# Cross attentions with heads of 16: scores by pairs of heads on row groups, weighted sums on column groups

**Profile.** The page is one execution under the profiler, slowest core; times in us unless marked ns, Lnnn a source line. Parts: engine busy times, 40 slices in busy tenths (PEclk is TensorE's granted clock), DMA queues, the critical chain, the costliest instruction groups (busy, mean ns, idle before and its releaser), DMA issues. The chain is left out here.

```text
span 4391.5 us, 51599 instructions
## 1 busy us (share of the span) xinstructions
PE 3728.9 (85%) x16536; PEld 1938.9 (44%) x16536; DVE 3031.7 (69%) x4136; ACT 2374.2 (54%) x4513; POOL 2115.3 (48%) x2144
## 2 busy tenths in 40 slices
PE   8999999999988678888888878888888768878887
PEld 4444444444444244444444444444444434344442
DVE  5425436364363399999999999999999956464553
ACT  2334323333232477777777677776777636355462
POOL 1003112031030378887788877887888833132130
PEclk9999999999999799999999999999999989999999
DMA  3010000000000533223332233322432110000000
GB/s 148 36 60 1 1 20 1 10 10 1 15 1 0 143 92 87 75 82 94 92 87 73 79 94 87 87 84 79 112 87 80 48 47 1 6 1 7 1 6 5
DMA packets 134299, 224.03 MB, mean 51 GB/s; under 512 B 19152, under 2 KB 118736, under 8 KB 125200
## 3 DMA queue, kind: packets, MB, share of 16 engines
q1 hardware_dynamic: 134032, 220.74, 17.2%
HBM read 190.45 MB, written 30.24 MB: 50 GB/s over the span
## 5 line engine op out<-in xcount | busy, mean ns | idle before, releaser
L2085 POOL TENSOR_TENSOR m_db<-m_u,m_bb 128x512 f32<-128x512 f32 (+1 forms) x1280 | 1465.7, 1165 | 398.4 <-DVE m_hh L2036 395.9
L2036 DVE TENSOR_TENSOR_SCAN m_hh<-psum,m_kept,m_db 128x512 f32<-128x512 f32 (+1 forms) x1024 | 1195.9, 1204 | 24.0 <-ACT psum L1812 23.0
L1812 ACT ACTIVATE psum<-m_dt,m_am 128x512 f32<-128x512 f32 (+1 forms) x1280 | 818.7, 645 | 316.9 <-DVE m_hh L2036 314.0
L1741 PE MATMUL psum<-cst,m_hh 128*128 128x128 f32 x4608 | 651.5, 282 | 318.3 <-DVE m_yt L2051 241.9
L1741 PEld LDWEIGHTS psum<-cst,m_hh 128*128 128x128 f32 x4608 | 522.0, 144 | 727.9 <-DVE m_yt L2051 492.6
L1751 PE MATMUL psum<-m_ys,cst 128*128 128x512 f32 x1024 | 542.0, 611 | 0.0
L2051 DVE SCALAR_TENSOR_TENSOR m_yt<-psum,m_bc,m_yt 128x512 f32<-128x512 f32 x600 | 439.2, 732 | 51.2 <-PE psum L1741 48.8
L798 POOL TENSOR_SCALAR a_pr<-a_pr,a_ri 128x512 f32<-128x512 f32 x256 | 174.7, 695 | 607.9 <-DVE a_ri L612 607.9
L1824 ACT ACTIVATE m_ys<-psum,m_bc 128x512 f32<-128x512 f32 x512 | 346.2, 676 | 32.9 <-PE psum L1741 31.3
L798 POOL TENSOR_SCALAR c_pr<-c_pr,c_ri 128x512 f32<-128x512 f32 x256 | 172.9, 695 | 361.4 <-DVE c_ri L731 361.4
L652 ACT ACTIVATE a_pr<-psum,a_mx 128x512 f32<-128x512 f32 x256 | 173.7, 684 | 267.1 <-DVE a_mx L602 267.1
(11 more groups left out here) (245 smaller groups left out, 5663.8 us busy)
## 6 DMA issues: line engine op xcount, KB each, us to landing
m_bb<-b_rows SPq DMA_DIRECT2D x48, 1024.0 KB, 4.7
m_bb<-b_rows SPq DMA_DIRECT2D x32, 768.0 KB, 4.4
m_xr<-x_line SPq DMA_DIRECT2D x120, 192.0 KB, 4.1
m_xr<-x_line SPq DMA_DIRECT2D x128, 160.0 KB, 3.7
m_xr<-x_line SPq DMA_DIRECT2D x128, 128.0 KB, 3.4
m_xr<-x_line SPq DMA_DIRECT2D x128, 96.0 KB, 3.6
x_line<-m_yg SPq DMA_DIRECT2D x32, 192.0 KB, 3.5
m_wa<-w_in SPq DMA_DIRECT2D x4, 1376.0 KB, 7.4
```

Of the source, the lines that this page charges most:

```text
L1741: mm = nc.tensor.transpose(s[:, e * P:(e + 1) * P], hh[:, (DS * g + n) % HH, e, t * P:(t + 1) * P], ident)
L1812: nc.scalar.activation(bank(DECAY[u % len(DECAY)])[:, 0:w], dt[:, g % 2, e, 0:w], ACT.Exp, scale=am[:, layer_of(g) % 2, e * DS + n:e * DS ...
L2036: nc.vector.tensor_tensor_scan(hh[:, (DS * g + n) % HH, e, 0:w], bank(DECAY[u % len(DECAY)])[:, 0:w], db[:, u % 4, 0:w], kept[:, n, e:e + ...
L2085: nc.gpsimd.tensor_tensor(db[:, u % 4, 0:w], us[:, g % 2, e, 0:w], bb[:, at % 2, n % 4, 0:w], ALU.mult).then_inc(pool_done, pr.pool.step(f ...
```

**Timings so far.**

- time, median of 3: 4389.56 us (4388.86 to 4398.58)
- span of the profiled execution: 4391.5 us
- TensorE busy (its own weight loads apart): 3728.9 us, 85%
- VectorE busy: 3031.7 us, 69%
- ScalarE busy: 2374.2 us, 54%
- GpSimd busy: 2115.3 us, 48%

**Task.**

```
def _mha(q_in, kv_in, wq, bq, wk, bk, wv, bv, wo, bo):   # HEADS 16, HD 16
    q = (q_in @ wq.T + bq).reshape(b, -1, HEADS, HD).transpose(0, 2, 1, 3)
    k = (kv_in @ wk.T + bk).reshape(b, -1, HEADS, HD).transpose(0, 2, 1, 3)
    v = (kv_in @ wv.T + bv).reshape(b, -1, HEADS, HD).transpose(0, 2, 1, 3)
    scores = jnp.einsum('bhqd,bhkd->bhqk', q, k) * HD ** (-0.5)
    p = jax.nn.softmax(scores, axis=-1)
    o = jnp.einsum('bhqk,bhkd->bhqd', p, v)
    ...
    return o @ wo.T + bo
```

**Patch.** In the cross attentions of layers 0 and 3, a unit is now one pair of heads for all 512 queries, and no longer 8 heads for 128 queries. The four units of one group of 128 features are made together: 16 matmuls with 32 rows each, on four row groups, of 128 columns, with one semaphore step after the last. The key matrix shrinks from 512 to 128 columns per group. A value matrix has 32 columns per pair, and the weighted sums are four matmuls of 512 columns on four column groups, each with its own 32 output partitions, not summed. In layer 3 the first group's weighted sums are issued inside the unit loop. Key and value matrices are each made by one VectorE instruction rather than 2 and 8.

```
@@ pe_cross (layer 3) @@
+                def weighted(g):
+                    b, emptied = self.lin.take(f"{name} o {g}", p.dve, f"{name} o {g} out")
+                    if emptied:
+                        pe.wait_ge(*emptied)
+                    pe.wait_ge(act_done, p.act.at(f"{name} flipped {4 * g + 3}"))
+                    for hp in range(4):
+                        mm = nc.tensor.matmul(b[32 * hp:32 * hp + 32, :], vbd[:, g, hp, :], self.pt[:, g, hp, :],
+                                              start=True, stop=True)
+                    mm.then_inc(pe_done, p.pe.step(f"{name} o {g}"))
+
                 for u in range(len(units) + 3):
-                    if u < len(units):
+                    if u < len(units) and wide_heads:
                         scores(u)
+                    if u < len(units) and not wide_heads and u % 4 == 0:
+                        self.pe_narrow_scores(pe, name, u // 4, q, kbd)
                     if u >= 3:
                         flip(u - 3)
                     if beside:
                         beside(u)
-                pe.wait_ge(act_done, p.act.at(f"{name} flipped {len(units) - 1}"))
+                    if not wide_heads and u == 8:
+                        weighted(0)
...
                 else:
-                    for g in range(2):
-                        b, emptied = self.lin.take(f"{name} o {g}", p.dve, f"{name} o {g} out")
-                        if emptied:
-                            pe.wait_ge(*emptied)
-                        for hp in range(4):
-                            mm = nc.tensor.matmul(b, vbd[:, g, hp, :], self.pt[:, g, hp, :],
-                                                  start=hp == 0, stop=hp == 3)
-                        mm.then_inc(pe_done, p.pe.step(f"{name} o {g}"))
+                    weighted(1)
+
+            def pe_narrow_scores(self, pe, name, g, q, kbd):
+                p = self.prog
+                found = [self.scr.take(f"{name} s {4 * g + r}", p.dve, f"{name} shifted {4 * g + r}") for r in range(4)]
+                for _, emptied in found:
+                    if emptied:
+                        pe.wait_ge(*emptied)
+                for qt in range(NT):
+                    for r, (b, _) in enumerate(found):
+                        rows = slice(32 * r, 32 * r + 32)
+                        mm = nc.tensor.matmul(b[:, qt * P:(qt + 1) * P], q[rows, g, qt * P:(qt + 1) * P],
+                                              kbd[rows, g, :], start=True, stop=True)
+                mm.then_inc(pe_done, p.pe.step(f"{name} s of {g}"))
+
+            def narrow_keys(self, kbd, keys):
+                return nc.vector.tensor_tensor(
+                    kbd.rearrange("p g (s k) -> p g s k", s=2),
+                    keys.unsqueeze(2).to_broadcast([P, 2, 2, KEYS]),
+                    cst[:, C_PAR:C_PAR + 2].unsqueeze(1).unsqueeze(3).to_broadcast([P, 2, 2, KEYS]), ALU.mult)
+
+            def narrow_values(self, vbd, values):
+                return nc.vector.tensor_tensor(
+                    vbd.rearrange("p g h (s d) -> p (g h) s d", s=2),
+                    values.rearrange("p (f s d) -> p f s d", s=2, d=16),
+                    cst[:, C_M64:C_M64 + 2].unsqueeze(1).unsqueeze(3).to_broadcast([P, 8, 2, 16]), ALU.mult)
@@ layer 0, TensorE @@
                         for j in range(8):
                             if b is not None:
                                 st.pe_linear(pe, f"{b} l0 up", w0("w1", 2, FF), lns[b % 2], ND, [j], pr.act)
-                            if a is not None:
-                                scores0(a, j)
+                            if a is not None and j in (0, 5):
+                                st.pe_narrow_scores(pe, f"{a} x0", j // 5, q0(a), kbd0(a))
...
                             for g in range(2):
-                                product(f"{a} x0 o {g}", pr.dve, f"{a} x0 o {g} out",
-                                        [(slice(0, T), vbd0(a)[:, g, hp, :], pt0(a)[:, g, hp, :], hp == 0, hp == 3)
-                                         for hp in range(4)])
...
+                                for hp in range(4):
+                                    mm = nc.tensor.matmul(bk[32 * hp:32 * hp + 32, :], vbd0(a)[:, g, hp, :], pt0(a)[:, g, hp, :],
+                                                          start=True, stop=True)
+                                mm.then_inc(pe_done, pr.pe.step(f"{a} x0 o {g}"))
```

More of the change, by code:

```diff
@@ L430, in scores @@
                         pe.wait_ge(*emptied)
[L431 to L436, removed]
+                    for f in range(4):
+                        mm = nc.tensor.matmul(b[:, f * P:(f + 1) * P], q[:, 4 * g + f, qt * P:(qt + 1) * P],
+                                              kbd[:, 4 * g + f, :], start=True, stop=True)
                     mm.then_inc(pe_done, p.pe.step(f"{name} s {u}"))
@@ L455, in pe_cross @@
                         beside(u)
-                pe.wait_ge(act_done, p.act.at(f"{name} flipped {len(units) - 1}"))
+                    if not wide_heads and u == 8:
+                        weighted(0)
                 if wide_heads:
+                    pe.wait_ge(act_done, p.act.at(f"{name} flipped {len(units) - 1}"))
                     for f in range(8):
@@ L464, in pe_cross, with dve_cross @@
                 else:
-                    for g in range(2):
-                        b, emptied = self.lin.take(f"{name} o {g}", p.dve, f"{name} o {g} out")
-                        if emptied:
-                            pe.wait_ge(*emptied)
-                        for hp in range(4):
-                            mm = nc.tensor.matmul(b, vbd[:, g, hp, :], self.pt[:, g, hp, :],
-                                                  start=hp == 0, stop=hp == 3)
-                        mm.then_inc(pe_done, p.pe.step(f"{name} o {g}"))
-            def dve_cross(self, dve, name, beside=None):
+                    weighted(1)
[21 more added lines that the diff above has]
+                    cst[:, C_M64:C_M64 + 2].unsqueeze(1).unsqueeze(3).to_broadcast([P, 8, 2, 16]), ALU.mult)
+            def dve_cross(self, dve, name, wide_heads, beside=None):
                 p = self.prog
@@ L478, in shift @@
                 def shift(u):
-                    dve.wait_ge(pe_done, p.pe.at(f"{name} s {u}"))
+                    dve.wait_ge(pe_done, p.pe.at(f"{name} s {u}" if wide_heads else f"{name} s of {u // 4}"))
                     s = self.full(f"{name} s {u}").rearrange("p (h k) -> p h k", k=KEYS)
@@ L507, in dve_cross, with act_cross @@
                         beside(u)
-            def act_cross(self, act, name, beside=None):
+            def act_cross(self, act, name, wide_heads, beside=None):
                 p = self.prog
@@ L520, in act_cross @@
                         act.wait_ge(pe_done, p.pe.at(f"{name} t {v}"))
-                        nc.scalar.activation(self.pt[:, g, :, qt * P:(qt + 1) * P],
-                                             self.full(f"{name} t {v}").rearrange("p (h t) -> p h t", h=4), ACT.Copy)\
-                            .then_inc(act_done, p.act.step(f"{name} flipped {v}"))
+                        src = self.full(f"{name} t {v}")
+                        if wide_heads:
+                            dst, src = self.pt[:, g, :, qt * P:(qt + 1) * P], src.rearrange("p (h t) -> p h t", h=4)
+                        else:
+                            dst = self.pt[:, v // 4, v % 4, :]
+                        nc.scalar.activation(dst, src, ACT.Copy).then_inc(act_done, p.act.step(f"{name} flipped {v}"))
                     if beside:
@@ L858, in kbd0 @@
             def kbd0(b):
-                return own[b % 2][:, 2:4, :]
+                return own[b % 2][:, 2, 0:2 * P].rearrange("p (g k) -> p g k", g=2)
             def vbd0(b):
-                return own[b % 2][:, 4:6, :].rearrange("p g (h m) -> p g h m", h=4)
+                return own[b % 2][:, 4, 0:2 * P].rearrange("p (g h m) -> p g h m", g=2, h=4)
             def a0(b):
@@ L875, in weights0 @@
                 return st.pr[:, u, :] if u < 6 else st.norm[:, u - 4, :]
-            units0 = [(qt, g) for g in range(2) for qt in range(NT)]
             q1, q2, hid, k1 = slot_a, slot_b, slot_c, slot_d
@@ L994, in query0 @@
                         st.pe_linear(pe, f"{n} q0", w0("q", 2, D), x_of(n), 2, range(2), pr.dve)
[L996 to L1002, removed]
                     def flip0(a, u):
@@ L1057, in _ @@
                             for g in range(2):
-                                product(f"{a} x0 o {g}", pr.dve, f"{a} x0 o {g} out",
-                                        [(slice(0, T), vbd0(a)[:, g, hp, :], pt0(a)[:, g, hp, :], hp == 0, hp == 3)
-                                         for hp in range(4)])
+                                bk, freed = st.lin.take(f"{a} x0 o {g}", pr.dve, f"{a} x0 o {g} out")
+                                if freed:
+                                    pe.wait_ge(*freed)
+                                for hp in range(4):
```

(29 more changed lines are left out.)

**After the run.** The edit saved 1.0% of the run time.

The kernel with the change took 4348.44 us (median of 4 runs, 4339.66 to 4352.05), the kernel before beside it 4391.21 us (4 runs, 4388.86 to 4398.58). The ratio is 0.9897 with a 95% interval of 0.9885 to 0.9909: about 45 us, or 1.0%, less (42.8 us between the medians).

A forecast was written before the change was run, and what follows sets the result against it. The prediction took TensorE to set the pace in layer 0 and a chain of waits to bound layer 3's cross attention. It counted 24 us saved in each, 48 in sum: 4389.6 - 48 = 4342 us, range 4318 to 4368.

The forecast's parts named there:

- The two products run side by side: Cross attentions of layers 0 and 3: about 1.5 us for 16 small score matmuls, not 3.5; 1.2 for four sums, not 4.3.
- the saved TensorE work: Layer 0, per sequence: scores from 7 to about 3 us, sums from 7 to about 2.4; about 33 us in all.
- the discount of 9 us: Layer 0: of about 33 us of saved TensorE work only 24 counted, for the waits around softmax and norms.
- The first sequence, with no MLP beside it: Layer 0: the first sequence has no MLP to hide under and gains less; no size given.
- 24 us forecast: Layer 3's cross attention: net about 6 us saved per sequence, 24 for four sequences.
- The sums' part: Layer 3, per sequence: the weighted sums on the chain fall from 8.7 to about 1.3 us, 7.4 saved.
- VectorE's later start and its wait for the second four units: Layer 3, per sequence: VectorE starts about 0.6 us later and waits about 0.7 us more, both lost.
- The value matrix: Layer 3, per sequence: its making on the chain falls from 1.69 to about 0.5 us, 1.2 saved.
- the low clock: Layer 3: TensorE leaves the softmax slow and the next matmuls pay for that, about 1 us lost per sequence.
- Early sums: Layer 3: the first group's sums go into VectorE-bound softmax time, leaving about 1.3 us of sums on the chain.
- The way to slower that was named: Neither group kind overlaps, layer 3's VectorE waits 5 us more, next 16 records run half speed; about 4415 us; slower: chance 0.04.

**Why the kernel became 1% faster, and where the prediction was right or wrong.**

**Main cause.** The weighted sums on column groups. Layer 0 became 31.0 us shorter and layer 3 20.2 us. In layer 0 TensorE is busy almost without a break, so nearly all that it no longer does comes off the span. In layer 3 the sums stood alone on the chain of waits. With the full-width sums put back alone the kernel took 4374.6 us, against 4348.4 for the change and about 4392 before. With the full-width scores put back, and in layer 3 both groups' sums at the end, it took 4355.0, too near the change for the times alone to tell. By the traces the sums account for 22.8 us in layer 0 and 9.1 in layer 3, the scores for 10.6 and 2.7. In layer 3 these don't add up to the 20.2 us that it gained. Each kernel with a half put back also ran layer 3's output projections faster, by 7.2 us in sum with the full-width sums and by 1.0 with the full-width scores, and the place of the first group's sums counts as well (below).

**The two products run side by side: right.** The prediction took row-group times from the self attention's matmuls and expected 1.5 us for 16 score matmuls and 1.2 for four sums. Measured at full clock: 1.17 us for the 16 score matmuls, and 1.92 us for the eight sums of layer 0. The Trainium skill, "TensorEngine Tiling (Array Packing)", section "Theoretical Speedup", gives up to four times for a dimension of 32. This trace stays below that: 6.9 to 2.2 us for the scores of eight units, 3.1 times, and 6.9 (8 x 0.86 again, matmuls of the same size) to 1.92 us for eight sums, 3.6 times.

**Layer 0: right in kind, too small.** The prediction put the saved TensorE work at about 33 us (scores from 7 to 3 us per sequence, sums from 7 to 2.4) and counted 24 of it, the rest lost to waits around softmax and norms. Measured: 31.0 us. The larger part of the 7 us between lies in the saved work. At full clock scores went from 6.9 to 2.2 us and sums from 6.9 to 1.9, 9.7 us per sequence or 39 in all, 6 more than forecast. Against the discount of 9 us, 8 were lost (39 less 31), but hardly to the waits that it named. In three of the four sequences the MLP of the sequence before runs beside the attention, and there 8.7 of the 9.7 us arrived on average. TensorE waited for the last copies ahead of the sums (2.1 us in the three) and for the norms (4.9 us) as long as before; what it newly waited for was 0.8 us in each, for the MLP's activations. Five extra matmuls put into each of the three, 12.8 us of work, moved the end of layer 0 by 14.2 us. The first sequence, with no MLP beside it, lost the most, as the prediction had said in kind. It kept 5.0 of its 9.7 us (the next sequence's scores start at 76.60 us and not at 81.61): the second group of scores needs four empty PSUM banks at once, and TensorE stood still for them. From the timeline of the kernel after:

```profile
32.13 2.09 PE L488 MATMUL psum<-a_slots 32*128 32x128 f32 x32 [6.19 <-DVE a_pr L1335]
34.15 7.09 PE L982 MATMUL psum<-a_norm,a_slots 128*128 128x64 f32 x32
```

After 6.19 us of waiting, the next 32 records took 7.09 us, against 3.68 before. The granted clock of the stretch from 25 to 55 us was 0.77, and 0.94 before.

**Layer 3: 24 us forecast, 20.2 measured; two terms were off.** The sums' part was right: from their start to the projection's start it was 10.3 us per sequence before, on average, and 2.5 after, 7.8 saved for the 7.4 forecast. VectorE's later start and its wait for the second four units were put at 1.3 us. From the query projection's start to the last sums' start it was 34.4 us on average before and 35.4 after, 1.0 more; but the query projections, which the change doesn't touch, met a better clock and took 0.4 us less per sequence (21.1 us in sum before, 19.4 after), so these two cost about 1.4. The value matrix was forecast to save 1.2 us and saved nothing: from the end of the output projection to the MLP's first product, where it is made, it was 10.9 us before and after in each of the first three sequences, and 10.2 in the fourth, and still 10.9 with the matrix made in eight pieces again. It was on the chain of waits before (1.69 us), but only by a near tie. In the kernel before, TensorE's own matmuls for the norm end together with it:

```profile
3969.66 1.88 PE L361 MATMUL psum<-c_late_norm,cst 128*128 128x512 f32 x4
3969.86 1.68 DVE L2389 TENSOR_TENSOR c_vbd<-psum,cst 128x128 f32<-128x128 f32 x8 [1.22 <-PE psum L2249]
```

The matmuls end at 3971.54 us, the value matrix at 3971.54 too. And the low clock, put at 1 us per sequence, cost more, 1.8 us in the output projection. Together 7.8 less 1.0 less 1.8, 5.0 us per sequence.

**The low clock: named, but undersized.** The output projection behind the sums took 3.7 us in each sequence before, and 6.26, 5.99, 6.06 and 3.71 after: 1.8 us more per sequence. The last sums themselves and the turns of tiles ran slow too. The clock was low around these sums before the change as well (0.69 in the last 11 us of one sequence's softmax, 0.82 during its sums), but the eight long sums, 8.7 to 10.2 us, were then the ones that ran slow, and the clock was back at 1.00 for the projection. With the full-width sums put back the projection took 3.7 us in each sequence again; with the full-width scores back but the short sums kept it took 6.04, 5.78, 3.71 and 5.40. Giving TensorE throw-away work inside the softmax, and nothing else, brought the granted clock from 0.62 to 1.00 in its second half (in the second sequence), the projection to 3.7 us in every sequence, layer 3 down by another 10.8 us, and the kernel to 4331.2 us. The Trainium skill says of it in "TensorE: Matmul & The Clock Gate", Part 1, that "the default state is throttled, and activity releases the throttle"; the granted clocks here agree (1.00 over those 14 us with the added work, 0.62 without). So the change took away work, the long sums above all, that had brought the clock up for the matmuls behind it.

**Early sums were no gain.** The prediction counted it in the change's favour that half of the sums runs inside the VectorE-bound softmax. With them moved to the end and nothing else changed, layer 3 became 5.8 us shorter and the kernel took 4333.2 us (one run). There they fill the 0.78 us in which TensorE waits for the last copies, 3.1 us in the four sequences, and what they add to the chain is more than paid back by a projection at full clock, 3.7 us in every sequence: 1.6 us less from these sums to the projection's end. Some 1.3 us of the 5.8 is one query projection that met a better clock.

**The way to slower that was named** (neither kind of group overlaps, and the matmuls behind a thinner TensorE run at half speed) needed groups that don't overlap. They do, and the half-speed records alone did not turn the sign.

**The total: partly luck.** The time forecast, 4342 us, lies 6 us below the measured one. Layer 0 gave 7 us more than forecast and layer 3 4 us less, and these errors offset each other in part. The two together gave 51.2 us in the profiled pair, but the timed kernels lie 43 to 45 us apart. That includes the spread of layers 1 and 2, which came to 6 us between executions; no more is known of the difference.

**What to carry to other kernels.**

Ask first which limit a stretch has. Where an engine has no gaps, work taken from it is worth nearly its full time (8.7 of 9.7 us here), and a discount "for waits" needs a wait in the rows to rest on; where the product stands alone on a chain, count also what the next matmuls will pay when TensorE has done less before them. A small instruction that the chain of waits names is worth taking away only if nothing else ends right behind it; try it with the instruction made longer before counting on it. Work moved off the chain into a gap is not always a gain: here the sums were worth more at the end, where they filled a wait for copies and brought the clock up for the projection.

**What the runs showed of the hardware that was not expected.**

Throw-away work on TensorE (turns of tiles issued three times) made the kernel faster: 4331.2 us against 4348.4, with the granted clock at 1.00 and not 0.62 over 14 us of a softmax. And 32 records of 32x128 score matmuls took 1.17 us at full clock and 2.09 to 2.13 us at the low one. In layer 3 the second group met the low clock in each of the four sequences, after TensorE had waited 1.9 to 2.3 us for its four banks; with the turns issued three times that wait was 0.15 us, and the group still took 2.1 us, so the wait right before it is not what slowed it.
